# Gathered rows and expert weights in rings of eight tiles in place of four, in a block of attention and mixture of experts

### Which function is being tuned?

```python
# x: 8 x 256 tokens of 256; shift, scale and gate rows come from silu(c) @ wmod
h = _layernorm(x, axis=-1) * (1 + ca) + sa
x = x + ga * attn(h, ...)          # 16 heads, causal, fourth power of q.k in place of exp
h = _layernorm(x, axis=-1) * (1 + cb) + sb
x = x + gb * ffn(h, ...)

# ffn: 64 experts, inner size 176, top 6 of them for each of the 2048 tokens
probs = softmax(h @ gate_w.T)
topk_w, topk_idx = top_k(probs, 6); topk_w = topk_w / topk_w.sum()
y[e] = silu(h @ w1[e].T) @ w2[e].T
routed_out = sum over the six e of topk_w * y[e]
shared_out = silu(g) * u @ shared_down.T     # g, u = split(h @ shared_gate_up.T)
out = routed_out + shared_out
```

### What was edited?

RING, the number of slots for gathered rows, their indices and both weights, goes from 4 to 8. The buffers of the split parts and of the rows to be stored stay at four, under a new name, PARTS. The unrolled bodies of the loops of each engine hold eight tiles in place of four, with half as many rounds. The load of the gate rows now reports on the semaphore of the shared weights, and not on one of its own. The list stays at 160 tiles. GpSimd's and SyncE's loops are written by RING alone, and so have no line in the diff: eight gathers and eight pairs of weights are issued ahead, and the later ones wait for tile t - 8.

```diff
@@ constants
-RING = 4
+RING = 8
+PARTS = 4
@@ buffers (ti, xg, w1b, w2b are [.., RING, ..] as before)
-        hx_hi = late("hx_hi", [IP, RING, IC, P], F32R)
+        hx_hi = late("hx_hi", [IP, PARTS, IC, P], F32R)
...
-        yb = late("yb", [P, RING, E])
+        yb = late("yb", [P, PARTS, E])
@@ sync
             sp.dma_start(gate_row[:, :, :], rows_dram[:, 3 * E:4 * E].unsqueeze(0).broadcast_to([P, B, E]))\
-                .then_inc(s_gr, 16)
+                .then_inc(s_ws, 16)
@@ tensor
-                products = [(h[:, slot, i, :], w[:, slot, i, :]) for i in range(IC)
+                products = [(h[:, slot % PARTS, i, :], w[:, slot % PARTS, i, :]) for i in range(IC)
...
-            step(2, 0, 2, first=True)
-            step(3, 0, 3, first=True)
+            for r in range(2, RING):
+                step(r, 0, r, first=r < 4)
...
-            inner(g + 3, LOOPS, 3)
-            for t in (g + 1, g + 2, g + 3):
+            inner(SLOT_TILES - 1, LOOPS, RING - 1)
+            for t in range(SLOT_TILES - 3, SLOT_TILES):
                 outer(t, t % RING)
...
-            pe.wait_ge(s_ws, 16 * 3)
+            pe.wait_ge(s_ws, 16 * 4)
@@ scalar
+                part = slot % PARTS
                 act.wait_ge(s_w2[slot], 16 * (rnd + 1))
-                a(w2_hi[:, slot, :, :], w2b[:, slot, :, :], ACT.Identity).then_inc(s_w2h, 1)
+                a(w2_hi[:, part, :, :], w2b[:, slot, :, :], ACT.Identity).then_inc(s_w2h, 1)
...
             with act.Fori(1, SLOT_TILES // RING) as q:
                 for r in range(RING):
                     highs(RING * q + r, q, r)
-                    store(RING * q + r - 3, (r - 3) % RING)
+                    store(RING * q + r - 3, (r - 3) % PARTS)
@@ vector
+            def two_before(r, q):
+                return RING * q + r - 2, RING // PARTS * q + (r - 2) // PARTS, (r - 2) % PARTS
...
-            with dve.Fori(1, SLOT_TILES // RING - 1) as q:
+            LAST = SLOT_TILES // RING - 1
+            with dve.Fori(1, LAST) as q:
                 for r in range(2, 2 + RING):
                     copy_x(RING * q + r + 1, (r + 1) % RING)
-                    lows(RING * q + r, r % RING, (RING * q + r - 2, q, r - 2))
+                    lows(RING * q + r, r % RING, two_before(r, q))
```

More of the change, by code:

```diff
@@ L214, in build @@
         hx = late("hx", [IP, 2, IC, P])
-        hx_hi = late("hx_hi", [IP, RING, IC, P], F32R)
-        hx_lo = late("hx_lo", [IP, RING, IC, P], F32R)
-        w2_hi = late("w2_hi", [IP, RING, IC, E], F32R)
-        w2_lo = late("w2_lo", [IP, RING, IC, E], F32R)
-        yb = late("yb", [P, RING, E])
+        hx_hi = late("hx_hi", [IP, PARTS, IC, P], F32R)
+        hx_lo = late("hx_lo", [IP, PARTS, IC, P], F32R)
+        w2_hi = late("w2_hi", [IP, PARTS, IC, E], F32R)
+        w2_lo = late("w2_lo", [IP, PARTS, IC, E], F32R)
+        yb = late("yb", [P, PARTS, E])
         ki = late("ki", [P, TPG, TOPK], U32)
@@ L251, in build @@
         s_bc = sem("rows_broadcast")
-        s_gr = sem("gate_rows_broadcast")
         s_xr = sem("rest_of_x_loaded")
@@ L333, in build @@
         s_w2 = [sem(f"w2_loaded{i}") for i in range(RING)]
-        s_yd = [sem(f"rows_stored{i}") for i in range(RING)]
+        s_yd = [sem(f"rows_stored{i}") for i in range(PARTS)]
         s_xt = sem("rows_turned")
@@ L1052, in highs, with store @@
                 act.wait_ge(s_hx, tile + 1)
-                a(hx_hi[:, slot, :, :], hx[:, b, :, :], ACT.Identity).then_inc(s_hxh, 1)
-            def store(tile, slot):
+                a(hx_hi[:, part, :, :], hx[:, b, :, :], ACT.Identity).then_inc(s_hxh, 1)
+            def store(tile, part):
                 act.wait_ge(s_yb, tile + 1)
-                act.dma_start(y_dram[bass.ds(tile * P, P), :], yb[:, slot, :]).then_inc(s_yd[slot], 16)
+                act.dma_start(y_dram[bass.ds(tile * P, P), :], yb[:, part, :]).then_inc(s_yd[part], 16)
             for g in range(RING):
                 highs(g, 0, g, first=g < 2)
-            store(0, 0)
+                if g >= 3:
+                    store(g - 3, (g - 3) % PARTS)
             with act.Fori(1, SLOT_TILES // RING) as q:
@@ L1064, in _ @@
                     highs(RING * q + r, q, r)
-                    store(RING * q + r - 3, (r - 3) % RING)
+                    store(RING * q + r - 3, (r - 3) % PARTS)
             for t in range(SLOT_TILES - 3, SLOT_TILES):
-                store(t, t % RING)
-            for slot in range(RING):
-                act.wait_ge(s_yd[slot], 16 * (SLOT_TILES // RING))
+                store(t, t % PARTS)
+            for part in range(PARTS):
+                act.wait_ge(s_yd[part], 16 * (SLOT_TILES // PARTS))
             act.sem_inc(s_ystored, 1)
@@ L1374, in copy_x, with copy_y @@
                 v.tensor_copy(xgT[:, b, :, :].rearrange("p c n -> p (c n)"), PS[:, b, 0:E]).then_inc(s_xT, 1)
-            def copy_y(tile, rnd, slot, first=False):
-                b = slot % 2
+            def copy_y(tile, fours, part, first=False):
+                b = part % 2
                 dve.wait_ge(s_m2, tile + 1)
                 if not first:
-                    dve.wait_ge(s_yd[slot], 16 * rnd)
-                v.tensor_copy(yb[:, slot, :], PS[:, 6 + b, 0:E]).then_inc(s_yb, 1)
+                    dve.wait_ge(s_yd[part], 16 * fours)
+                v.tensor_copy(yb[:, part, :], PS[:, 6 + b, 0:E]).then_inc(s_yb, 1)
             def share(step):
@@ L1398, in lows @@
             def lows(tile, slot, between=None):
+                part = slot % PARTS
                 dve.wait_ge(s_w2h, tile + 1)
-                v.tensor_tensor(w2_lo[:, slot, :, :], w2b[:, slot, :, :], w2_hi[:, slot, :, :].bitcast(F32), ALU.subtract)
+                v.tensor_tensor(w2_lo[:, part, :, :], w2b[:, slot, :, :], w2_hi[:, part, :, :].bitcast(F32), ALU.subtract)
                 if between is not None:
@@ L1404, in lows @@
                 dve.wait_ge(s_hxh, tile + 1)
-                v.tensor_tensor(hx_lo[:, slot, :, :], hx[:, slot % 2, :, :], hx_hi[:, slot, :, :].bitcast(F32),
+                v.tensor_tensor(hx_lo[:, part, :, :], hx[:, slot % 2, :, :], hx_hi[:, part, :, :].bitcast(F32),
                                 ALU.subtract).then_inc(s_parts, 1)
+            def two_before(r, q):
+                return RING * q + r - 2, RING // PARTS * q + (r - 2) // PARTS, (r - 2) % PARTS
             copy_x(0, 0, first=True)
@@ L1410, in _ @@
                 copy_x(g + 1, (g + 1) % RING, first=g == 0)
-                lows(g, g % RING, (g - 2, 0, g - 2, True) if g >= 2 else None)
-                if g >= 3:
+                lows(g, g % RING, (*two_before(g, 0), g < 2 + PARTS) if g >= 2 else None)
+                if 3 <= g < 6:
                     dve.wait_ge(s_share, g - 2)
-                if g >= 2:
+                if 2 <= g < 6:
                     share(g - 1)
-            with dve.Fori(1, SLOT_TILES // RING - 1) as q:
+            LAST = SLOT_TILES // RING - 1
+            with dve.Fori(1, LAST) as q:
                 for r in range(2, 2 + RING):
                     copy_x(RING * q + r + 1, (r + 1) % RING)
-                    lows(RING * q + r, r % RING, (RING * q + r - 2, q, r - 2))
[L1420 to L1426, removed]
+                    lows(RING * q + r, r % RING, two_before(r, q))
+            for r in range(2, RING):
+                if r < RING - 1:
+                    copy_x(RING * LAST + r + 1, r + 1)
+                lows(RING * LAST + r, r, two_before(r, LAST))
+            dve.wait_ge(s_share, 4)
+            for r in range(RING, RING + 2):
+                copy_y(*two_before(r, LAST))
             def gated_up(n, i, wait=None):
@@ L1446, in _ @@
                     gated_up(k - 1, k - 1)
-            dve.wait_ge(s_gr, 16)
+            dve.wait_ge(s_ws, 16 * 4)
             gate_rows = gate_row[:, :, :].rearrange("p b f -> p (b f)")
```

### What did one profiled run look like?

The page is one execution under the profiler, slowest core; times in us unless marked ns, Lnnn a source line. Parts: engine busy times, 40 slices in busy tenths (PEclk is TensorE's granted clock), DMA queues, the critical chain, the costliest instruction groups (busy, mean ns, idle before and its releaser), DMA issues.

```text
span 875.9 us, 17949 instructions
## 1 busy us (share of the span) xinstructions
PE 651.0 (74%) x4273; PEld 510.6 (58%) x4273; DVE 569.0 (65%) x1369; ACT 388.9 (44%) x815; POOL 430.6 (49%) x590
## 2 busy tenths in 40 slices
PE   3977977977977435689999988888887787784330
PEld 2545454565555313578888878888787684453120
DVE  2455645645735559687778777778775679954544
ACT  2345355355355229466656666566564552000000
POOL 3132432333333018666666555564664534777774
PEclk9978978977986855699999999999999999986865
DMA  7062262063064023289999999998999983333332
GB/s 252 7 113 76 73 106 40 29 130 57 0 139 78 16 65 108 88 266 280 283 292 287 290 279 281 279 279 279 280 261 234 233 240 103 102 111 114 108 113 79
DMA packets 91225, 141.19 MB, mean 161 GB/s; under 512 B 15320, under 2 KB 64184, under 8 KB 90688
## 3 DMA queue, kind: packets, MB, share of 16 engines
q1 hardware_dynamic: 55360, 85.30, 34.7%
q0 software_dynamic: 12800, 34.62, 15.8%
q10 hardware_dynamic: 23040, 20.98, 7.3%
HBM read 103.06 MB, written 25.20 MB: 146 GB/s over the span
## 4 chain that ended last, share of the span: by engine, by line
SPq 25%; issue 19%; PE 18%; POOL 17%; DMA 11%; DVE 5%; ACT 4%; POOLq 1%; ACTq 0%; DVEq 0%
POOL yg L1592 10%; SPq L374 9%; SPq L516 7%; DMA w2b<-w_t 4%; SPq L520 4%; SPq L524 4%; PE PS L592 3%; POOL xg L1570 3%; DMA xg<-h_rows,ti 3%; PE PS L409 2%; PE PS L607 2%; PE PS L608 2%; POOL hot_s L1556 2%; DMA k_stack<-k_hi 1%; POOL ti L1579 1%
## 5 line engine op out<-in xcount | busy, mean ns | idle before, releaser
L1570 POOL DMA_INDIRECT xg<-h_rows,ti x156 | 162.4, 1041 | 130.1 <-POOL ti L1579 104.1
L807 PE MATMUL PS<-xgT,w1b 128*88 128x128 f32 x1280 | 173.7, 280 | 33.0 <-DMA w1b<-w_t 29.9
L807 PEld LDWEIGHTS PS<-xgT,w1b 128*88 128x88 f32 x1280 | 147.4, 160 | 51.5 <-issue 42.7
L1047 ACT ACTIVATE w_hi<-w2b 88x512 fp32r<-88x512 f32 x160 | 100.9, 631 | 127.9 <-DMA w2b<-w_t 121.9
L1401 DVE TENSOR_TENSOR w_lo<-w2b,w_hi 88x512 fp32r<-88x512 f32 x160 | 110.4, 690 | 72.2 <-ACT w_hi L1047 70.3
L1592 POOL DMA_INDIRECT yg<-expert_rows,ki x96 | 94.7, 987 | 37.3 <-issue 24.4
L819 PE MATMUL PS<-w_hi,hx_hi 88*128 88x256 f32 x320 | 104.1, 325 | 0.1
L1533 POOL TENSOR_SCALAR_AFFINE_SELECT s<-s 128x512 f32<-128x512 f32 x64 | 48.6, 760 | 89.7 <-ACT s L979 89.6
L1276 DVE TENSOR_TENSOR s<-s 128x768 f32<-128x768 f32 x64 | 49.3, 773 | 66.3 <-POOL s L1533 64.7
L819 PE MATMUL PS<-w_hi,hx_lo 88*128 88x256 f32 x320 | 91.0, 284 | 0.0
L819 PE MATMUL PS<-w_lo,hx_hi 88*128 88x256 f32 x320 | 90.6, 283 | 0.0
(11 more groups left out here) (176 smaller groups left out, 1100.3 us busy)
## 6 DMA issues: line engine op xcount, KB each, us to landing
w1b<-w_t SPq DMA_DIRECT2D x160, 176.0 KB
w2b<-w_t SPq DMA_DIRECT2D x160, 176.0 KB
expert_rows<-yb ACTq DMA_DIRECT2D x160, 128.0 KB
k_stack<-k_hi SPq DMA_DIRECT2D x64, 64.0 KB, 2.4
mod_row<-modulation_rows SPq DMA_DIRECT2D x4, 1024.0 KB, 5.1
q_stack<-q_hi SPq DMA_DIRECT2D x56, 64.0 KB, 2.3
xg<-h_rows,ti POOLq DMA_INDIRECT x156
q_stack<-q_lo SPq DMA_DIRECT2D x32, 64.0 KB, 2.4
```

Source lines behind the costliest of these rows:

```text
L807: last = mm(PS[0:IP, 4 + b, i * P:(i + 1) * P], w1b[:, slot, c, i * IP:(i + 1) * IP], xgT[:, b, c, :], start=(c == 0), stop=(c == EC - 1))
L1047: a(w2_hi[:, slot, :, :], w2b[:, slot, :, :], ACT.Identity).then_inc(s_w2h, 1)
L1570: g.indirect_dma_start(out=xg[:, slot, :], out_offset=None, in_=h2_dram, in_offset=bass.IndirectOffsetOnAxis(ap=index, axis=0)).then_inc(s ...
```

### How fast was the old version?

| what | value |
|---|---|
| median of the runs | 883.65 us |
| profiled execution, its own time | 877.64 us |
| span of the trace | 875.9 us |
| granted TensorE clock, mean | 0.875 |
| busy in the span: TensorE matmul | 651.0 us (74%) |
| VectorE | 569.0 us (65%) |
| ScalarE | 388.9 us (44%) |
| GpSimd | 430.6 us (49%) |
| moved by DMA | 141.19 MB, mean 161 GB/s |

### Faster or slower?

The edit saved 1.1% of the run time.

| | before | after |
|---|---|---|
| median of 10 runs | 884.97 us | 876.16 us (867.49 to 881.25) |
| ratio | | 0.9886, 95% interval 0.9854 to 0.9919 |
| profiled execution, its own time | 877.64 us | 875.75 us |
| span of the trace | 875.9 us | 874.0 us |

The kernel became 1.1% faster, about 9 to 10 us. The ratios leave out the profiled execution and any run that lies over 1.5% above its kernel's fastest, so a ratio can differ a little from that of the two medians.

A forecast was written before the change was run, and what follows sets the result against it. In the expert stage no engine was full and short waits for weights set the pace; without them GpSimd's chain would. 9 us from 115 tiles plus 3 us from the last part made 12 us less, 872 us, range 862 to 884.

The forecast's parts named there:

- The waits that set the pace are for weights: Expert stage, 480 to 520 us: ScalarE's 44.4 us and TensorE's 11.1 us waits of 120 should go with rings of eight.
- no single engine was full there: Expert stage, 480 to 520 us: a tile took 2.17 us, of which TensorE was busy 1.97 us.
- What then sets the pace lies close by: Expert stage after the change: GpSimd's 1.27 us busy plus 0.81 us wait, 2.08 us a tile, whatever the depth.
- The sum: Whole kernel: 9 us from 115 tiles and 3 us from the last part, 12 us less, giving 872 us.
- 9 us for tiles before the last part: Expert stage, 115 tiles: each goes from 2.17 to about 2.09 us, if the DMA engines' last 6% can be used.
- the head: Around 340 to 350 us, DMA engines at 0.02: four more tiles of weights land there, a little gain without a figure.
- 3 us for the last 32 tiles: Last part, 680 to 720 us: the deeper stock spares perhaps 3 us, though depth adds no bandwidth.
- bound by the transfers, the gathers among them: Last part, 680 to 720 us: transfers set 2.56 us a tile, at DMA 0.95 and only 231 GB/s.
- The way to the other side: Expert stage: DMA engines at 0.94 already the limit, 2.20 us a tile, near 888 us; no chance of its own given.

### Why was the prediction right in its time, and where its steps were off?

The forecast was 872 us, in a range of 862 to 884, faster by over 1% likeliest. Measured were 876.16 us against 884.97, a ratio of 0.9886 (0.9854 to 0.9919).

**The main cause of the gain.** It has two parts, of about the same size in the two profiled executions, and only the first is depth.

The first part is the stock at the start of the expert stage. Eight tiles of weights and rows in place of four were loaded before TensorE needed them, and the twenty tiles from VectorE's 8th copy of turned rows to its 28th took 39.0 us in place of 42.5.

The second part is SyncE's queue, which issues the two weight loads of every tile. It reads the expert's number (0.44 us), issues two loads (0.34 and 0.35 us), does arithmetic between them and turns its loop. That takes at least 2.16 us a tile with a loop body of four tiles and 2.06 with one of eight. In the body of four the step with the turn took at least 2.40 us and the others 1.99 to 2.20. In the body of eight they took 2.30 and 1.96 to 2.04, and the turn comes half as often. The change doubled the bodies along with the rings. Before the change SyncE waited for nothing in the hundred tiles behind the 28th. It issued on average 1.97 us after the slot had come free, and a tile took 2.21 us. After the change GpSimd held the pace, and the hundred tiles took 218.2 us in place of 221.2.

That SyncE was the limit is read from the traces. Three kernels with bodies of four took 219.7 to 221.2 us for these hundred tiles, also when GpSimd's work was moved ahead, and SyncE waited in none of them. Seven with bodies of eight took 207.6 to 218.2 us, whichever ring was deep. With the slow gathers of the last 32 tiles taken away, by indices spread over 128 rows, the kernel with both rings at four and bodies of four took 872.72 us, and with bodies of eight the weights alone at eight 861.75, the gathered rows alone at eight 858.40, both 856.77. No run has bodies of eight with both rings at four, so the share of the unrolling in the 9 to 10 us was not measured by itself.

**"The waits that set the pace are for weights", and four more tiles of lead remove them: the waits went, but not for that reason.** This is the step that failed, and the forecast time came out near the mark partly by luck. The ring did not hold the loads back between 440 and 560 us, since SyncE issued them late to slots already free. The forecast said that no single engine was full there, but the busy shares on which it relied do not count SyncE's issuing, and its queue was full. It gave the unrolled loop bodies no price at all. Rings of eight by themselves don't keep the waits away. With rings and bodies of eight and GpSimd's index copies moved ahead, SyncE was again the limit, on average 8.8 us behind the free slots, and ScalarE waited 43.1 us and TensorE 6.2 us for weights, in a kernel that was faster. Nor did the longest wait tell the pace. ScalarE, busy 24.90 us of 40 before the change, waited 44.4 us of 120 for the second weight. With weights in rings of four and rows in one of eight it still waited 39.8 us, and the kernel was as fast as with both at eight.

**"What then sets the pace lies close by", GpSimd's chain at 2.08 us a tile: right in kind, too small in size.** After the change GpSimd was full, 121.3 us of work and waits in 120 us for 56 tiles, so 2.17 us a tile in that stretch. The gather itself took 1109 ns there, against 1022 before, and the gap behind the index copy 0.81 us. With the next tile's indices copied ahead of the gather, the kernel with rings of eight took 859.44 us, 17 us less, at 2.026 us a tile. The same edit with rings of four brought only 4 us (882.35 against 886.49, ratio 0.9941), since SyncE held the pace. The forecast also had TensorE unable to go much under 2.08 us. In the faster kernel it needed 1.78 us a tile over the twenty tiles from the 8th to the 28th. By the Trainium skill, page "GPSIMD Engine Reference", section "When to use GPSIMD", GpSimd itself writes the descriptors of a DMA issued through it. The trace of the kernel after agrees in that each gather between 440 and 560 us kept the engine busy for 0.97 us or more.

**The sum.** The forecast counted 9 us for tiles before the last part. The traces give (2.197 - 2.142) x 120 = 6.6 us. More than half of it, 3.5 us, is the head, for which the forecast named a little gain and put nothing into its sum. It counted 3 us for the last 32 tiles; they went from 82.0 to 84.6 us in the profiled executions. That term had the wrong sign there, though its reason, that depth adds no bandwidth, held.

**The last part, "bound by the transfers, the gathers among them": right, and the gathers were the cause.** No token fills tiles 128 to 159, so all their indices are 0 and each of their gathers reads one row of 1 KB 128 times. Spread over 128 rows, the last 32 tiles took 67.0 us in place of 84.6 and the kernel with rings of eight 856.77 us. A gather's packet held a DMA engine for 0.34 us against 0.14. With this removed, the change is worth 872.72 - 856.77 = 16 us by the medians, which come from different groups of runs, and 12 us by the two ratios (0.9817 and 0.9682), against 9 to 10 us as the change stands. That the unfilled tiles took part of the gain away is likely, but the intervals do not settle how much. The Trainium skill, page "DMA: Bandwidth & Descriptors", section "Latency and other measured facts", puts HBM's access latency at 0.2 us on average and 2 us at high load. No run here measured a single access.

**The way to the other side** named in the forecast, more transfers in flight that only delay rows and stores, 888 us, did not come for the whole stage. Its premise, that the DMA engines at 0.94 and 286 GB/s were already the limit, did not hold: with the index copies moved ahead they moved 335 GB/s between 400 and 420 us. A form of it was seen in the last part, where VectorE waited 17.0 us of 60 for stores to land.

### What carries over to other kernels?

Before a ring is made deeper, look at whether the queue that fills it ever waits for a slot. If it doesn't, as SyncE's here before the change, the ring is not the limit, and what counts is the work of that queue for each tile: here one read of an expert's number, two issues and a quarter of a loop turn, 2.16 us at the least. The busy shares do not show this, and the chain that ended last does. When a change makes rings deeper and unrolls loops at once, run the unrolling alone. Judge a wait by whether the engine that waits paces the others, not by its length. Then look at what the freed engine runs into: here GpSimd's index copy and gather, and copying the index one tile earlier brought more than the rings had. Point the indices of padding at different rows, not all at row 0.

### What was not expected of the hardware?

- Gathers of one and the same row of 1 KB are slow and slow everything beside them: 0.34 us of an engine per packet against 0.14, and the core moved 210 GB/s in place of 290 at nearly full DMA engines.
- The DMA share alone did not say how much room was left: a share of 0.98 stood beside 206 GB/s in one kernel of this case and beside 335 GB/s in another, so a share of 0.94 before the change was no sign of a limit.
- SyncE's queue needed at least 2.16 us to issue two loads of 176 KB whose place in memory depends on a number that it reads first, with a loop turn every four tiles, and 2.06 us with a turn every eight. None of it is counted as busy.
- GpSimd's gather waited 0.81 us behind a one-column copy of 0.19 us and more on the same engine, in every tile. When the copy was that of the next tile, which this gather did not need, the gap from gather to gather still was 0.83 us at least, in place of 1.01.
